# The half slice of a field-interaction layer as one rounded matmul, with the sums of y1 moved between engines

## The edit

The half slice of each stage is now made in all 128 partitions, four copies of each product. ScalarE rounds z (z_far) and VectorE subtracts the high part where bit 1 of the partition number is set (far_lows); the filter w_far is treated alike by bit 0. One float32r matmul (far_pass) then sums high times high, high times low, low times high and low times low, in place of the float32 slice, and it comes last. GpSimd makes the half slice first (e = 0), and the two double slices after it (e = 1 and 2).

ScalarE rectifies y1 into y1_plus and GpSimd adds it to the running sum before column 3, in place of VectorE. In the last stage GpSimd makes a quarter of far_z ahead of its pair addition, y1_plus of the last three columns is added by accumulating matmuls with the identity, and VectorE makes one addition at the end. Before the first matmuls on the embeddings, three warming matmuls wait for three of the gathers' landings, where one did.

```diff
@@ -45,8 +45,9 @@
 HALF = F // 2
 XF = F + HALF
 DOUBLED = F + HALF + SHIFTS - 1
-UNITS = ((0, 1), (2, 3), (4,))
+UNITS = ((0, 1), (2, 3))
...
+MADE = NU + 1
...
@@ -109,12 +110,13 @@
 
 FIRST_Z_AT = ((0, 6), (1, 2), (1, 5))
 FIRST_MM_AT = (2, 5)
-Y0_AT = (3, 2)
+Y0_AT, HIGH_Y0_AT = (3, 2), (3, 1)
+FAR_ROUND_AT, FAR_LOW_AT, FIRST_FAR_LOW_AT = (1, 2), (2, 4), (1, 6)
 REDUCE_K = 7
-RELU_AT = (1, 3)
-Y1_AT = ((2, 5),)
-FAR_AT = ((0, 1), (0, 6), (1, 1), (1, 6))
-FAR = F // len(FAR_AT)
+RECTIFY_AT = (1, 4)
+ADD_BEFORE = 3
+FAR_AT = ((0, 1), (1, 1), (2, 1))
+FAR = F // (1 + len(FAR_AT))
...
-        w0_both = sb("w0_both", [P, 2, U0, N])
...
+        z_far = sb("z_far", [P, COLS], F32R)
+        w_far = sb("w_far", [P, N], F32R)
...
-                sp.dma_start(xs[p][half, U0 - 1, :], far).then_inc(x_loaded[p], NDMA)
+                far = bass.AP(src.tensor, src.offset + HALF * COLS, [[COLS, F], [0, SHIFTS], [1, COLS]])
+                sp.dma_start(xs[p][:, U0 - 1, :], far).then_inc(x_loaded[p], NDMA)
 
 
...
 
-                p, js, part = v % 2, slices(u), rows_of(u)
-                if u == 0:
-                    pool.wait_ge(x_loaded[p], X_LOADS * NDMA * ((v + p) // 2))
+                p, js = v % 2, slices(u)
                 pool.wait_ge(unit_done, NU * (v - 2) + u + 1)
-                nc.gpsimd.tensor_tensor(z[part, js, :], xs[p][part, js, :],
-                                        xp[p][part, :, :].broadcast_to((part.stop, len(UNITS[u]), COLS)),
+                nc.gpsimd.tensor_tensor(z[:, js, :], xs[p][:, js, :], xp[p][:, :, :].broadcast_to((P, len(UNITS[u]), COLS)),
                                         ALU.mult).then_inc(z_made, 1)
+
+            def far_pairs(v):
+
+                p = v % 2
+                pool.wait_ge(x_loaded[p], X_LOADS * NDMA * ((v + p) // 2))
+                pool.wait_ge(z_far_made, v - 1)
+                nc.gpsimd.tensor_tensor(z[:, U0 - 1, :], xs[p][:, U0 - 1, :], xp[p][:, 0, :], ALU.mult).then_inc(z_made, 1)
 
             def is_five(q, e):
 
...
 
+            def far_product():
+
+                pool.wait_ge(far_x_loaded, NDMA)
+                pool.wait_ge(y0_last_made, 1)
+                nc.gpsimd.tensor_tensor(far_z[:, 0:FAR, :], far_z[:, 0:FAR, :],
+                                        y0_last[:, :].unsqueeze(1).broadcast_to((P, FAR, P)),
+                                        ALU.mult).then_inc(far_z_by_pool, 1)
+
+            def add_1(q):
+
+                pool.wait_ge(y1_rectified, q + 1)
+                if q > 1:
+                    pool.wait_ge(acc1_made, q - 1)
+                nc.gpsimd.tensor_tensor(acc1[:, :, :], acc1[:, :, :], y1_plus[:, :, :], ALU.add).then_inc(acc1_made, 1)
...
@@ -497,12 +536,26 @@
                 if k == 1:
                     pool.wait_ge(z0_made, HALF_MADE[0])
                 low_filter_1(k)
+                if k == 0:
+                    pool.wait_ge(lane_split, 5)
+                    pool.wait_ge(w_far_high, 1)
+                    nc.gpsimd.tensor_tensor(less_w[:, :], w_far[:, :].bitcast(F32), less_high[:, 1:2].broadcast_to((P, N)),
+                                            ALU.mult).then_inc(w_far_scaled, 1)
+                    pool.wait_ge(w_far_scaled, 1)
+                    nc.gpsimd.tensor_tensor(w_far[:, :], less_w[:, :], w0[:, U0, :], ALU.add).then_inc(w_far_made, 1)
             for q in range(QS):
                 for e in range(DC):
                     if DC * q + e == D - 1:
                         break
                     if 0 < q < QS - 1 and e in Z_AT:
-                        product(q + 1, Z_AT.index(e))
+                        if e == Z_AT[0]:
+                            far_pairs(q + 1)
+                        else:
+                            product(q + 1, Z_AT.index(e) - 1)
+                    if 1 < q < QS - 1 and e == ADD_BEFORE:
+                        add_1(q - 1)
+                    if (q, e) == (QS - 2, DC - 1):
+                        far_product()
                     pair(q, e)
                     fold(q, e)
                     if is_five(q, e):
...
                     if (q, e) == (QS - 1, 1):
-                        pool.wait_ge(acc1_made, QS - 1)
+                        add_1(QS - 2)
+                        pool.wait_ge(acc1_made, QS - 2)
                         sum_over(acc1[:, :, :].rearrange("p e n -> p (e n)"), sum1, 2, sum1_made)
...
 
+            def rectify_last(r):
+
+                act.wait_ge(reduced, DC * (QS - 1) + r + 1)
+                nc.scalar.activation(y1_plus[:, r, :], y1[:, r, :], ACT.Relu).then_inc(y1_last_rectified, 1)
+
+            def rectify(q):
+
+                act.wait_ge(reduced, DC * (q + 1))
+                if q > 1:
+                    act.wait_ge(acc1_made, q - 1)
+                nc.scalar.activation((y1_plus if q else acc1)[:, :, :], y1[:, :, :], ACT.Relu).then_inc(y1_rectified, 1)
+
             def high_y0(v):
 
-                act.wait_ge(unit_done, NU * v)
+                act.wait_ge(far_done, v)
+                if v == QS - 1:
+                    nc.scalar.activation(y0_last[:, :], ps_0[:, (DC - 1) * P:], ACT.Relu).then_inc(y0_last_made, 1)
                 nc.scalar.activation(yh[v % 2][:, :], ps_0[:, :], ACT.Relu).then_inc(yh_made, 1)
 
             def ahead_high_y0():
...
+
+            def far_filter_high():
+
+                act.wait_ge(w0_summed, 1)
+                nc.scalar.activation(w_far[:, :], w0[:, U0, :], ACT.Copy).then_inc(w_far_high, 1)
+
+            def far_high(v):
+
+                act.wait_ge(z_made, MADE * (v - 1) + 1)
+                if v > 1:
+                    act.wait_ge(far_done, v - 1)
+                nc.scalar.activation(z_far[:, :], z[:, U0 - 1, :], ACT.Copy).then_inc(z_far_high, 1)
 
             def copy_x(n, k):
 
...
@@ -617,13 +698,21 @@
                                 copy_rest(j)
                             if k == REST_RELU_AT:
                                 rest_high_y0()
+                        if q and (e, k) == RECTIFY_AT:
+                            rectify(q - 1)
                         if q < QS - 1:
-                            if (e, k) == Y0_AT:
+                            if (e, k) == FAR_ROUND_AT:
+                                far_high(q + 1)
+                            if (e, k) == HIGH_Y0_AT:
                                 high_y0(q + 1)
 
 
-            act.wait_ge(rest_turned, 1)
-            nc.scalar.activation(rest_t[:, :], ps_rest[:, 0:P], ACT.Copy).then_inc(rest_copied, 1)
+            act.wait_ge(acc1_made, QS - 2)
+            rectify_last(0)
+            rectify_last(1)
+            act.wait_ge(y1_turned, 1)
+            nc.scalar.activation(y1_last_t[:, :], ps_y1[:, 0:P], ACT.Relu).then_inc(y1_last_made, 1)
+            rectify_last(2)
             for m in range(0, H1 // P, 2):
                 act.wait_ge(h1_filled, m + 1)
                 nc.scalar.activation(h1[:, m, :], ps_h1[m][:, 0:P], ACT.Relu,
...
                 if e == 0 and q:
-                    dve.wait_ge(acc1_made, q)
+                    dve.wait_ge(y1_rectified, q)
                 dve.wait_ge(dve_taken, banks_before("D", q, e + 1))
                 dve.wait_ge(merged, g + 1)
                 nc.vector.tensor_reduce(y1[:, e, :], parts[:, e, 0:PART_UNITS, :].rearrange("p u n -> p n u"),
                                         AX.X, ALU.add).then_inc(reduced, 1)
 
-            def add_1(q):
-
-                dve.wait_ge(reduced, DC * (q + 1))
-                if q == 0:
-                    nc.vector.tensor_scalar(acc1[:, :, :], y1[:, :, :], 0.0, None, ALU.max).then_inc(acc1_made, 1)
-                else:
-                    dve.wait_ge(acc1_made, q)
-                    nc.vector.scalar_tensor_tensor(out=acc1[:, :, :], in0=y1[:, :, :], scalar=0.0, in1=acc1[:, :, :],
-                                                   op0=ALU.max, op1=ALU.add).then_inc(acc1_made, 1)
-
-            def add_last(y, made):
-
-                dve.wait_ge(sum1_made, made)
-                nc.vector.scalar_tensor_tensor(out=sum1[:, :], in0=y, scalar=0.0, in1=sum1[:, :],
-                                               op0=ALU.max, op1=ALU.add).then_inc(sum1_made, 1)
-
             def full_product(e):
 
...
-                if u == 0:
-                    dve.wait_ge(x_loaded[p], X_LOADS * NDMA * ((v + p) // 2))
-                    dve.wait_ge(first_done, 1)
-                nc.vector.tensor_tensor(z[part, js, :], xs[p][part, js, :],
-                                        xp[p][part, :, :].broadcast_to((part.stop, len(UNITS[u]), COLS)),
+                p, js = v % 2, slices(u)
+                nc.vector.tensor_tensor(z[:, js, :], xs[p][:, js, :], xp[p][:, :, :].broadcast_to((P, len(UNITS[u]), COLS)),
                                         ALU.mult).then_inc(z_made, 1)
 
+            def far_pairs(v):
+
+                p = v % 2
+                dve.wait_ge(x_loaded[p], X_LOADS * NDMA * ((v + p) // 2))
+                dve.wait_ge(first_done, 1)
```

(149 more changed lines are left out.)

## What the kernel has to compute

```python
def _cin_forward(inputs, filters):        # inputs e: (1024, F=32, D=32)
    x0 = inputs
    prev = inputs
    outs = []
    for W in filters:                     # (32*32, 128), then (32*128, 128)
        z = jnp.einsum('bhd,bmd->bhmd', x0, prev)
        b, h, m, d = z.shape
        z = z.reshape(b, h * m, d)
        cur = jax.nn.relu(jnp.einsum('bpd,pn->bnd', z, W[0]))
        prev = cur
        outs.append(cur)
    return jnp.sum(jnp.concatenate(outs, axis=1), axis=-1)

e = ...                                   # 32 table lookups of 32 floats for each example
h = jnp.concatenate([_cin_forward(e, (filter_0, filter_1)), dense_ctx], axis=1)
h = jnp.maximum(h @ W_top1 + b_top1, 0.0)
h = jnp.maximum(h @ W_top2 + b_top2, 0.0)
return h @ W_top3
```

## Baseline

| | before |
|---|---|
| time, median of 3 runs (lowest to highest) | 264.93 us (264.77 to 266.45) |
| time of the profiled execution | 265.46 us |
| its span on the slowest core (all cores) | 263.6 us (260.0 to 263.6) |
| mean granted TensorE clock of the cores | 0.980 to 0.993 |
| busy: TensorE / VectorE / ScalarE / GpSimd | 94% / 81% / 66% / 78% |
| chain that ended last: TensorE / VectorE / issue / ScalarE | 80% / 13% / 5% / 1% |
| GpSimd idle before its pair additions (L449), in total | 28.2 us, put down to ScalarE's banks |
| granted clock in 20 to 30 us, and from 30 us on | 0.72, and 1.00 |

### Its profile

One profiled execution on the slowest core, in us unless ns is written; L12 is line 12 of the kernel. 1 busy time (PEld: TensorE's weight loads), 2 busy tenths in 40 slices (PEclk: granted clock), 3 DMA queues, 4 the chain that ended last, 5 costly groups with the idle time before them and its releaser, 6 DMA issues.

```text
span 263.6 us, 3690 instructions; the slowest of 8 cores (260.0 to 263.6 us)
## 1 busy us (share of the span) xinstructions
PE 246.8 (94%) x1060; PEld 183.8 (70%) x1060; DVE 214.1 (81%) x452; ACT 174.1 (66%) x600; POOL 204.9 (78%) x131
## 2 busy tenths in 40 slices
PE   7827799999999999999999999999999999998895
PEld 3827566757787578757884788578857885785894
DVE  7415686996999599968996899779977997799992
ACT  3603284855898389938983898389938994799402
POOL 6784391984699959995999599959995999579930
PEclk9995999999999999999999999999999999999999
DMA  6993049943000493049303400240000000000000
GB/s 169 284 318 122 1 130 267 305 133 114 0 0 1 108 300 134 0 105 278 157 1 99 121 2 0 73 146 1 2 1 0 0 2 1 1 0 1 2 0 0
DMA packets 8614, 22.28 MB, mean 85 GB/s; under 512 B 1473, under 2 KB 1730, under 8 KB 8210
## 3 DMA queue, kind: packets, MB, share of 16 engines
q1 hardware_dynamic: 8176, 21.84, 27.8%
q0 software_dynamic: 416, 0.21, 0.6%
q10 hardware_dynamic: 2, 0.00, 0.0%
HBM read 21.25 MB, written 0.80 MB: 84 GB/s over the span
## 4 chain that ended last, share of the span: by engine, by line
PE 80%; DVE 13%; issue 5%; ACT 1%; POOL 0%; DVEq 0%; POOLq 0%
PE ps_a L976 31%; PE ps_d L976 26%; PE ps L925 12%; DVE y L671 4%; DVE parts L659 3%; PE ps_a L1011 3%; PE ps_d L1011 2%; PE ps_a L982 1%; PE ps L943 1%; DVE xs L693 1%; DVE looked L734 1%; DVE acc L681 1%; DVE parts L649 1%; PE ps_d L1087 1%; DVE rows L783 1%
## 5 line engine op out<-in xcount | busy, mean ns | idle before, releaser
L529 ACT ACTIVATE pools<-ps_a,rows 128x128 f32<-128x128 f32 x564 | 155.5, 378 | 50.3 <-PE ps_a L976 43.7
L449 POOL TENSOR_TENSOR paired_sum<-pools 128x1024 f32<-128x1024 f32 x31 | 74.1, 2391 | 28.2 <-ACT pools L529 28.2
L659 DVE SCALAR_TENSOR_TENSOR parts<-ps_d,rows,parts 128x128 f32<-128x128 f32 x304 | 82.1, 342 | 4.4 <-PE ps_d L976 2.0
L671 DVE TENSOR_REDUCE y<-parts 128x128 f32<-128x1024 f32 x31 | 61.8, 1992 | 0.0
L976 PE MATMUL ps_a<-wh,yh 128*128 128x512 f32 x141 | 54.9, 389 | 0.0
L976 PE MATMUL ps_a<-wl,yh 128*128 128x512 f32 x141 | 52.6, 392 | 0.4 <-ACT yh L569 0.4
L976 PE MATMUL ps_a<-wh,yl 128*128 128x512 f32 x141 | 52.6, 391 | 0.0
L976 PE MATMUL ps_d<-wh,yl 128*128 128x512 f32 x107 | 43.5, 406 | 0.8 <-DVE parts L659 0.6
L976 PE MATMUL ps_d<-wl,yh 128*128 128x512 f32 x107 | 42.2, 394 | 1.6 <-DVE parts L659 1.6
L976 PE MATMUL ps_d<-wh,yh 128*128 128x512 f32 x107 | 41.8, 390 | 0.0
L432 POOL TENSOR_TENSOR z<-xs,xp 128x1024 f32<-128x1024 f32 (+1 forms) x18 | 38.9, 2159 | 0.0
(11 more groups left out here) (105 smaller groups left out, 208.1 us busy)
## 6 DMA issues: line engine op xcount, KB each, us to landing
xs<-x_dram SPq DMA_DIRECT2D x28, 256.0 KB, 4.5
w_plain<-in_filter SPq DMA_DIRECT2D x1, 2048.0 KB, 11.3
looked<-x_last SPq DMA_DIRECT2D x1, 2048.0 KB, 11.9
xp<-x_dram SPq DMA_DIRECT2D x7, 256.0 KB, 3.0
parts<-in_filter SPq DMA_DIRECT2D x1, 1024.0 KB
parts<-in_filter SPq DMA_DIRECT2D x2, 512.0 KB
w<-in_w_top SPq DMA_DIRECT2D x2, 512.0 KB, 5.9
looked<-in_small_tables SPq DMA_DIRECT2D x1, 960.0 KB
```

Of the source, the lines that this page charges most:

```text
L449: nc.gpsimd.tensor_tensor(paired_sum[:, :, :], pools[:, e % 2, 0:n, :], pools[:, e % 2, n:2 * n, :], ALU.add).then_inc(paired, 1)
L529: ins = nc.scalar.activation(pools[:, e % 2, HB * a + i, :], ps_a[number % A_RING][:, i * N:(i + 1) * N], ACT.Copy, scale=rows[:, x:x + 1])
L659: ins = nc.vector.scalar_tensor_tensor(out=parts[:, e, i, :], in0=bank[:, i * N:(i + 1) * N], scalar=rows[:, x:x + 1], in1=parts[:, e, i, ...
L671: nc.vector.tensor_reduce(y1[:, e, :], parts[:, e, 0:PART_UNITS, :].rearrange("p u n -> p n u"), AX.X, ALU.add).then_inc(reduced, 1)
```

## A guess before measuring

The prediction took TensorE, never idle in the seven stages, as the bound: 264.9 - 4.7 (rounded matmul) + 2.1 (waits for GpSimd) - 2.0 (last stage) + 0.2 (filter load) = 260.5 us, range 257.8 to 262.8 us.

## Measured

The kernel now needs 1.1% less time.

In ten runs beside each other the changed kernel took 263.14 us (median; 261.74 to 263.4, and once 278.54, in a run in which one die was held back) and the kernel before 266.03 us (264.77 to 266.7). The ratio is 0.9887 with a 95% interval of 0.9863 to 0.9910: faster by 1.1%, some 3.0 us.

A forecast was written before the change was run, and what follows sets the result against it.

The forecast's parts named there:

- the give-back: Six stages: TensorE waiting for GpSimd's last double product returns 2.1 us of the 4.7 us saved.
- TensorE's saving of 0.67 us a stage: Seven stages making a next y0: half slice's 0.90 us replaced by a rounded matmul of 0.23 us, 4.7 us in all.
- The wait of 0.35 us for the last double product: After TensorE's first four passes: product ends at 140.3 to 141.2, wanted at 140.3; about 0.35 us in six stages.
- the 2.86 us of one product: GpSimd's second double product need not stretch to 2.86 us, so the last one starts up to 0.45 us earlier.
- GpSimd's addition to the running sum fits into its idle time: Before column 3: the addition, some 1.3 us, fits GpSimd's gap, 28.2 us in 11 places.
- The start, 0.2 us more: Kernel start: stays as it is, but the larger filter load may cost 0.2 us.
- the clock was already back at the warming: Kernel start: the warming lies where the clock has already recovered, so the start stays as it is.
- The last stage's 2.0 us: Last stage: some 1.0 us from the earlier last reduction, 0.4 from the sum's shorter turn, plus VectorE's relief; 2.0 us counted.
- The relief of VectorE ahead of its last reduction: Last stage: VectorE sheds the 1.89 us addition and smaller ones, counted as 0.6 of the 2.0 us.
- 0.4 us less was counted: Last stage, behind the last reduction's start: the shorter turn of the sum gives 0.4 us.

## Looking back

### Why the prediction was wrong

The direction was right, and so was the mechanism of the give-back: TensorE saves time in each stage, and GpSimd's last double product comes too late for it. The sizes were wrong. 4.4 us were forecast (1.7%) and 3.0 us came (1.1%). The changed kernel took 263.14 us, just above the range of 257.8 to 262.8. Part of that distance is no effect of the change: the forecast started from the 264.93 us of three runs, where ten runs beside the changed kernel gave 266.03 us for the kernel before. From there the same terms would have given 261.6 us, inside the range but still 1.5 us too fast. The forecast failed at two places, by some 0.9 us each. Between the first and the seventh slices 1.4 us came of 2.3, as the wait for the last double product was put too low in the regular stages and VectorE set the first one. Behind the seventh slices 1.4 us came of 2.3 (their own saving included), as the term for the last stage was too large.

The main cause of the measured outcome: the rounded matmul freed TensorE, but a regular stage is now a loop through GpSimd of 26.68 us, against 26.8 us before, so four of the stages gave only 0.12 us each. The loop is GpSimd's chain from column 3's pair addition to the end of the last double product (19.05 us), the float32 passes that wait for that product with the rounded pass and banks behind them (6.33 us), and ScalarE (1.30 us). Two runs show it by taking one term each: with the slices run one bank later, no work removed, a stage took 26.02 us; with VectorE's two-input instruction replaced by one with a single input (which leaves out the low parts of z) it took 26.25 us. With both it took 25.59 us, and the kernel 257.88 us.

Point by point:

- **TensorE's saving of 0.67 us a stage was too small, and it did not matter.** Where no wait comes in between, the slices up to the next bank took 4.58 us before and 3.67 us with the rounded pass: 0.91 us. A whole stage of TensorE without any wait was 25.46 us, against 26.8 before, 1.34 us less. Of the rest 0.1 us lies right behind the slices, where the first matmul of the bank took 0.34 us to the next before and 0.23 after, and some 0.24 us at two slow steps 5 us later that the changed kernel does not have; what made these slow was not looked for.
- **The wait of 0.35 us for the last double product was the first step that failed: the profile shows 0.96 us, and by the starts of the matmuls it cost 1.23 us.** The saving of 1.34 us less 1.23 is the 0.12 us that a regular stage gained, where 0.67 less 0.35 was forecast. The working allowed for a wait of up to 0.9 us, and I took the low part of it. I supposed that the 2.86 us of one product was a loss that goes away with VectorE's addition to the running sum. It did not go away. It came with either of the two VectorE instructions that have both inputs in SBUF, the addition to the running sum and the making of z_far's low part, and the change puts the second (the low part of z_far) right ahead of the last product, which took 2.81 us. With a single-input instruction in its place the product took 2.36 us. The Trainium skill, page "SBUF — State Buffer", section "Who interferes with whom", states that a VectorE instruction with two inputs in SBUF contends with a GpSimd instruction that reads SBUF. The pair of runs agrees with it.
- **The wait was also treated as something to subtract from TensorE's saving.** In a loop it is not: what TensorE saves outside the loop comes back as wait. The useful question was how much of TensorE's work stands behind the product that GpSimd finishes last. Before it was the half slice, two passes of 0.45 us; after it is four passes and the rounded one. Making the half slice first leaves time for its rounding on two more engines, and by these rows it lengthened the loop by about 1.3 us (2.2 in place of 0.9 us). This share is worked out and not measured: no run put the old order back.
- **The first stages were not looked at.** VectorE is the chain there, and its new instruction took 1.75 and 2.85 us on account of the same taking of turns with GpSimd. The first interval between slices gained 0.14 us; with the single-input instruction (0.68 us) it gained 1.26 us over the kernel before.
- **GpSimd's addition to the running sum fits into its idle time: right.** With the addition back on VectorE, GpSimd's idle time ahead of column 3 grew from 1.4 to 2.6 us and a stage from 26.69 to 27.14 us.
- **The start, 0.2 us more: nothing to be seen.** With the warming of the kernel before, one matmul in place of three, the changed kernel took 262.97 us. The first slices began at 53.4 us in the median core with the change and at 54.5 before it. The prediction held that the clock was already back at the warming. On three cores of the changed kernel it was not: the first five turns of the embeddings took 1.24 to 1.30 us there, at a granted clock of 0.50 to 0.66, and 0.74 us on the others.
- **The last stage's 2.0 us was the second step that failed.** With only the sums of y1 and the quarter of far_z moved, and the old half slice and warming, the kernel took 265.11 us, a ratio of 0.9966, and the stretch behind the seventh slices was 0.84 us shorter. The relief of VectorE ahead of its last reduction, which made up 0.6 of the 2.0 us, brought nothing: in the changed kernel VectorE stands idle for 4.4 us right there and waits for GpSimd (row below). GpSimd's last merge ended 34.37 us after the seventh slices, 0.6 us later than the 33.78 before, as GpSimd has more to do. The reduction began 0.10 us after it and not 1.93, so it began 1.2 us earlier in all (34.47 in place of 35.71). Behind its start the end came after 8.96 us and not 9.11, where 0.4 us less was counted: ScalarE's copy of 0.29 us is gone, but the last sum on TensorE takes 0.50 us in place of 0.34.

The last reduction of the changed kernel (core 2):

```profile
252.05 1.92 DVE L760 TENSOR_REDUCE y<-parts 128x128 f32<-128x1024 f32 x1 [4.41 <-POOL parts L496]
```

### What to carry to other kernels

When an engine of the chain gets faster, close the loop: add up what the next engine does from the instruction that is released by this one to the one that releases it, and see how much work of the first stands behind the last hand-over. Moving one bank ahead of the hand-over, with no work removed, was worth 0.66 us a stage here, some five times the 0.12 us that the change gave. And where VectorE and GpSimd are both busy, count VectorE's instructions with two inputs in SBUF as costs on both engines: in these traces up to one GpSimd instruction (2.85 us in place of 0.8) on VectorE and some 0.4 us on GpSimd's next one. An engine that stands idle ahead of the last hand-over gains nothing from being relieved; look first at which engine it waits for.

### What the runs showed of the hardware

An instruction of VectorE with two SBUF inputs and 512 columns took 0.80 us where GpSimd's running instruction had 0.2 us left, and 2.85 us where it had just begun; a single-input one of the same size took 0.68 us. In both of those cases GpSimd's next instruction was 0.4 us longer (2.80 and 2.84 us). The granted clock can fall at the very end of a kernel, after it has been full for over 200 us: with the slices one bank later, core 0's clock was 0.81 in the mean of the last 9 us and the second dense layer took 3.45 us in place of 2.00, behind an idle time of 1.29 us in which TensorE waited for the last rectified column. Core 3 waited 1.27 us at the same place and kept its clock. Four of the eight cores fell and four did not; why stays open.
